# A drain of GpSimd ahead of every sixteenth gather or scatter of a four-block graph network

**Trace summary.** The page is one execution under the profiler, slowest core; times in us unless marked ns, Lnnn a source line. Parts: engine busy times, 40 slices in busy tenths (PEclk is TensorE's granted clock), DMA queues, the critical chain, the costliest instruction groups (busy, mean ns, idle before and its releaser), DMA issues. The chain is left out here.

```text
span 6568.8 us, 45063 instructions
## 1 busy us (share of the span) xinstructions
PE 3142.8 (48%) x13056; PEld 2421.2 (37%) x13056; DVE 3662.3 (56%) x8866; ACT 1168.1 (18%) x1912; POOL 4296.4 (65%) x3949
## 2 busy tenths in 40 slices
PE   5699899996435434537775653211111001554000
PEld 2478765554334324426664443211111000343000
DVE  8734369997665556674445788533322148887000
ACT  0144454553222223311111110000000000000000
POOL 5644445555777177737765776888888831777776
PEclk9866689997666555556666665555555555776555
DMA  2011122222011222212332222222222234221001
GB/s 42 10 53 46 48 69 67 67 67 58 16 17 21 64 50 68 68 41 86 105 97 66 72 67 78 49 36 37 41 33 25 11 74 165 61 58 42 7 7 45
DMA packets 283355, 350.12 MB, mean 53 GB/s; under 512 B 133518, under 2 KB 204432, under 8 KB 281970
## 3 DMA queue, kind: packets, MB, share of 16 engines
q1 hardware_dynamic: 112158, 295.24, 13.3%
q0 software_dynamic: 169376, 41.40, 7.2%
q10 hardware_dynamic: 1576, 10.60, 0.7%
HBM read 231.06 MB, written 122.29 MB: 54 GB/s over the span
## 5 line engine op out<-in xcount | busy, mean ns | idle before, releaser
L2320 POOL DMA_INDIRECT acc<-l_rows,l_uniq x392 | 627.5, 1601 | 120.9 <-issue 107.8
L507 POOL DMA_INDIRECT pay<-in_x,gidx x392 | 437.1, 1115 | 367.0 <-DVE a_act_t L592 245.8
L2361 PE MATMUL ps_l<-l_msg,l_alike 128*128 128x16 f32 x784 | 176.2, 375 | 966.0 <-DVE l_msg L2424 966.0
L2541 POOL DMA_INDIRECT l_ring<-t_last,idx x392 | 379.4, 968 | 335.2 <-ACTq L2536 206.3
L779 POOL DMA_INDIRECT t_sort<-pay,c_pos x392 | 386.6, 986 | 310.3 <-DVE c_pos L845 207.5
L1456 POOL DMA_INDIRECT g_ring<-t_gat,idx x392 | 420.7, 1073 | 244.2 <-issue 114.5
L1786 POOL DMA_INDIRECT r_ring<-t_rel,idx x392 | 413.0, 1054 | 214.7 <-issue 110.7
L871 PE MATMUL ps_c<-plane,c_hit 128*128 128x400 f32 x1568 | 542.5, 499 | 2.3 <-ACT c_hit L797 2.3
L2361 PEld LDWEIGHTS ps_l<-l_msg,l_alike 128*128 128x128 f32 x784 | 170.9, 330 | 971.3 <-DVE l_msg L2424 971.3
L2307 POOL DMA_INDIRECT l_ring<-t_mix,idx x392 | 422.2, 1077 | 157.4 <-issue 118.5
L2097 POOL DMA_INDIRECT r_ring<-t_rel,idx x392 | 396.0, 1010 | 173.3 <-issue 117.4
(11 more groups left out here) (528 smaller groups left out, 8128.4 us busy)
## 6 DMA issues: line engine op xcount, KB each, us to landing
c_rows_d<-row_dst SPq DMA_DIRECT2D x98, 256.0 KB
l_keys<-row_at SPq DMA_DIRECT2D x49, 512.0 KB, 3.9
l_typs<-row_typ SPq DMA_DIRECT2D x49, 512.0 KB, 3.6
g_hs<-t_gat SPq DMA_DIRECT2D x30, 660.0 KB, 4.6
acc<-r_zero SPq DMA_DIRECT2D x60, 320.0 KB
t_rel<-r_row SPq DMA_DIRECT2D x30, 640.0 KB, 3.0
r_hs<-t_rel SPq DMA_DIRECT2D x30, 640.0 KB, 4.3
d_gain<-acc SPq DMA_DIRECT2D x30, 640.0 KB
```

The lines of the kernel that those rows point to most:

```text
L507: pool.indirect_dma_start(pay[:, s, 8:PAY], None, x, bass.IndirectOffsetOnAxis(gidx[:, s:s + 1], 0)).then_inc(gat_in[s % LANES], 16)
L2320: pool.indirect_dma_start(acc[r], bass.IndirectOffsetOnAxis(uniq[:, s:s + 1], 0), rows[:, (s // ES) % RR, s % ES, :], None, compute_op=ALU.add
L2541: pool.indirect_dma_start(ring[:, s, :], None, t_last, bass.IndirectOffsetOnAxis(idx2[:, s:s + 1], 0)).then_inc(gat_in[s % LANES], 16)
```

**Old kernel.**

| | before |
|---|---|
| median of 3 runs | 6551.95 us |
| the profiled execution | 6570.52 us, span 6568.8 us |
| GpSimd busy | 4296.4 us (65%), 3949 instructions |
| VectorE busy | 3662.3 us (56%) |
| TensorE matmuls / weight loads | 3142.8 us (48%) / 2421.2 us (37%) |
| ScalarE busy | 1168.1 us (18%) |
| mean granted TensorE clock | 0.636 |

**Computes.**

```python
edge_index = jnp.stack([src, dst])
h = jnp.maximum(_layernorm(x, axis=-1), 0.0)
x = x + _L0_gnn_ref(h, edge_index, ...)              # two attention layers
h = jnp.maximum(_layernorm(x, axis=-1), 0.0)
x = x + _L1_gnn_ref(h, edge_index, edge_type_8, ...)  # two relational layers
h = jnp.maximum(_layernorm(x, axis=-1), 0.0)
x = x + _L2_gnn_ref(h, src, dst, edge_weight)         # msg from x[src] and x[dst], summed by src
h = jnp.maximum(_layernorm(x, axis=-1), 0.0)
x = x + _L3_gnn_ref(h, edge_attr_16, ..., src, dst, edge_type_90)

# each block, in outline
h_src = h[src]                                        # the gather
h_out = jax.ops.segment_sum(msg, dst, num_segments=n_nodes)
```

**Patch.** A helper `breathe` drains GpSimd when the number of the transfer is 15 modulo 16. It is called ahead of a transfer, behind its `paced` wait, in seven loops of gathers and one loop of scatters. With T = 392 that makes 149 drains: 3 and 21 in the gathers from `t_gat1` (lines 954 and 1117), 24 in each of the gathers of lines 1456, 1786, 2097 and 2541, 5 in the first 80 gathers of line 2307, and 24 in the scatters of line 2551. The waits for landings stay at four back.

```diff
+def breathe(engine, s):
+
+    if s % 16 == 15:
+        engine.drain()
...
                     for s in range(EARLY):
                         paced(pool, gat_in, s)
+                        breathe(pool, s)
                         pool.indirect_dma_start(ring1[:, s, :], None, t_gat1,
...
                     for s in range(EARLY, T):
                         paced(pool, gat_in, s, EARLY)
+                        breathe(pool, s)
                         pool.indirect_dma_start(ring1[:, s, :], None, t_gat1,
...
                         paced(pool, gat_in, s)
+                        breathe(pool, s)
                         pool.indirect_dma_start(ring[:, s % (NR * QN), :], None, t_gat2,
...
                             paced(pool, gat_in, s)
+                            breathe(pool, s)
                             pool.indirect_dma_start(ring[:, s % (NR * QN), :], None, table,
...
                         paced(pool, gat_in, s)
+                        breathe(pool, s)
                         pool.indirect_dma_start(ring[:, s % (NR * QN), :], None, t_rel2,
...
                     for s in range(AHEAD):
+                        breathe(pool, s)
                         gather(s)
...
                         paced(pool, gat_in, s)
+                        breathe(pool, s)
                         pool.indirect_dma_start(ring[:, s, :], None, t_last,
...
                         paced(pool, sent, s)
+                        breathe(pool, s)
                         pool.indirect_dma_start(fin, bass.IndirectOffsetOnAxis(home_i[:, s:s + 1], 0),
```

**Effect.** New time over old: 1.054, so slower.

With the 149 drains the kernel took 6916.17 us (median of 8 runs, 6897.14 to 6929.63), beside 6564.97 us for the kernel before on the same chips: a ratio of 1.054, 95% interval 1.0525 to 1.0555, 351 us more, or 351.2 / 149 = 2.36 us for each drain. The profiled execution took 6904.16 us. All medians here are of fast executions; one slow execution, 8927.4 us of the kernel that waits and then drains, is left out of that kernel's median.

The account below looks back on a forecast made before the run. The prediction took the pace of GpSimd's transfers to bound much of the kernel; 110 drains on the path at 0.15 us each add 16 us, giving 6568 us. It forecast 6566 us, range 6548 to 6592.

Parts of the forecast that it names:

- That GpSimd paces the passes: Where the drains were added, the pace of GpSimd's transfers bounds much of the kernel.
- The pace of the last block: Last block: GpSimd is the path itself, scatters idle only for "issue"; 785 transfers take about 1.27 us of path each.
- the price of one drain: At each drain on the path: 0.15 us added, from an emptied engine costing about 0.17 us more, perhaps partly hidden.
- What one costs no row of this kernel shows: Claim that no profile row gives a drain's cost; nearest was a dependent GpSimd instruction starting after 0.24 us, not 0.07.
- The hidden part: Ahead of indirect transfers: the existing 0.30 us gap may hide the drain; if so, the time stays at 6553 us.
- The upper case: At the drains: each waits for the descriptors' own work, about 0.4 us, giving 6596 us.
- The count on the path: Of 149 drains, 101 on the path plus perhaps half of 24 in the first attention gather: about 110.
- The rival of a gain from less interference: Drains let the queue or VectorE catch up, recovering a tenth of interference in five passes: near 6530 us; faster 0.10.
- The 45 us: Loss to interference per pass, from transfers averaging 1073 ns at line 1456 and 959 ns at line 2551.

**Why the prediction was wrong.**

The kernel took 351 us more (6916.17 against 6564.97 us) because each of the 149 drains left GpSimd idle for 2.2 to 2.5 us longer than the usual gap of 0.30 us, and because GpSimd paces the passes that have drains. A gap is made of three parts, in the medians of all drains: 1.37 us until the last transfer has landed, 0.69 us until the drain ends, 0.70 us until the next transfer starts. With waits for the landings in place of the drains the kernel already took 305.6 us more than before (4.6%, against 5.4% with the drains): it pays the landing and the restart, but not the drain's own work. Drains at a third of the places (every forty-eighth transfer) cost 185.8 us.

- **That GpSimd paces the passes** was right, and so was the direction. The pace of the last block, its scatters without any idle time but "issue", was read rightly: its gathers and its scatters gave 54.5 and 54.1 us of the loss for 24 drains each.
- **The step that failed is the price of one drain, put at 0.15 us.** It was taken from the first microseconds of the kernel, where a small instruction that must wait for the one before it starts after 0.24 us instead of 0.07. That pair has no transfer in flight. A drain behind indirect transfers ends a median 0.69 us after the last of them has landed, 1.13 us (scatters) to 1.4 us (gathers) after GpSimd has finished handling it, and the next transfer starts another 0.71 us later: 2.53 to 2.83 us in all. When a second drain was put directly behind the first, it lasted 47 ns and the ratio to the kernel before was 1.0538 (1.0496 to 1.0579) against 1.054: the instruction itself costs next to nothing; the landing, the work for the transfers before it and the restart cost the rest.
- **"What one costs no row of this kernel shows" was not so.** The trace before has drains of GpSimd at the end of its blocks; they appear in the view by line of the block's own line, though in no sum of busy time. That of line 1778 (duration in ns):

```profile
L1778 POOLq DRAIN  x1: 5107/5107/5107, 3437.4 to 3437.4; - x1
```

  Nine blocks with indirect transfers end in such a drain, of 4.4 to 5.2 us in eight of them and of 0.5 us in one, although all transfers have landed there. Any of them would have spoken against 0.15 us. The second clue also stood in the trace before: a scatter is handled in 0.96 us and lands after 2.1 us.

```profile
L2551 POOL DMA_INDIRECT fin<-X,home_i x393: 954/958/1455, 6048.1 to 6543.5; - x197
...
DMA to landing us min/median/max: 2.1/2.1/2.6
```

- **The hidden part.** The prediction allowed that the gap of 0.30 us might hide the drain. It does not: the sequencer reaches the drain two transfers early, but the next transfer starts only 0.7 us after the drain has ended, so the gap grows to 2.53 us (scatters) and more.
- **The upper case, a drain that waits for the descriptors' own work at about 0.4 us (6596 us),** came nearest, though the range ended below it, at 6592 us: a drain does have work to do for the transfers before it. But no row or run gives 0.4 us, and it left out the landing and the restart. The work is 0.082 us for each transfer since the drain before: with the landings waited for beforehand, a drain behind 16 transfers lasted 1.34 us.
- **The count on the path, 110 of 149,** was too small. By the lengths of the passes all of them count: 21 drains in the first attention gather gave 49.6 us, not half, and the 24 in the first relational layer, which was not counted (no other engine waited for its gathers before), gave 58.0 us; VectorE now waits 104.0 us for them. At the measured 2.36 us even 110 drains would have made 260 us, so the price was 16 times too low and the count 1.35 times.
- **The rival of a gain from less interference** (near 6530 us) did not show: the gathers of line 1456 took 1073 ns before and 1069 ns after, the scatters 959 ns in both. The 45 us were not shown to be interference either: they compare the mean of gathers with that of scatters, and the median gather took 944 ns, less than a scatter.

The 0.69 us between the last landing and the end of a drain are half of the 1.34 us of work behind 16 transfers, and they go with the number of transfers: 0.33 us behind 7, 1.02 us behind 24, 2.00 us behind 48 where the landing came late. So half of the work follows the last landing, and the other half can run beside it. What stays open is what this work is, and why a restart takes 0.70 us; no run shows either.

**What to carry to other kernels.**

On a queue of transfers that an engine issues itself, a drain is a wait for landings, so price it by the landing that trails the handling, by the work for the transfers since the drain before (0.082 us each here, half of it after the landing) and by the restart (0.70 us here), and look for drains that the program already has before saying that no row shows one. Where waits for a landing some transfers back already pace the queue, a drain adds a stop and takes nothing away. A wait that belongs to the transfer itself restarts it 0.26 us after the landing; with the same wait as instructions of their own ahead of it, the transfer started a median 0.85 us after the landing.

**What the runs showed of the hardware.**

- A GpSimd drain has work to do for each indirect transfer since the drain before, even when all have landed: 0.78 us behind 9 transfers, 0.86 behind 10, 1.34 behind 16 and 4.63 behind 56 (the last at the end of the block of line 937 before), and 3.97 us behind 48, counted from the end of GpSimd's handling, where the last transfers were still in flight; 0.082 us each and 0.04 us more. Half of it, 0.041 us each, comes after the last landing: 0.33 us behind 7 transfers, 0.69 behind 16, 1.02 behind 24, in the trace after the change. The drain of a block's end after the change, behind 9 transfers, in ns:

```profile
L1787 POOLq DRAIN  x1: 779/779/779, 3611.6 to 3611.6; - x1
```

- This work does not grow without end: behind 392 gathers the drain lasts 5.11 us, behind 336 it lasts 0.55 us. At 0.082 us each these are 62 and 6 transfers, what is left of 392 and 336 when 66 are taken off five times. That the queue tidies by itself after every 66 gathers is argued from these two figures alone; no run tried it, and it does not carry to scatters: behind 392 scatters into `t_sort` (line 760) the drain lasts 4.38 us, where this count gives 5.12. Lines of the trace before, in ns:

```profile
L1112 POOLq DRAIN  x1: 545/545/545, 2144.9 to 2144.9; - x1
...
L760 POOLq DRAIN  x1: 4383/4383/4383, 1566.2 to 1566.2; - x1
```

- So a third of the drains is not a third of the price: one at every forty-eighth transfer costs 185.8 / 49 = 3.8 us, one at every sixteenth 2.36 us.
